# The layer norm ahead of the query and key products, by groups of four blocks

## The edit

The class `Norm` is no longer used. Each group of four blocks (the seventh has one) is normed by DVE alone in two parts, with one root on ACT between them. Groups 0 and 1 are normed first; the others at blocks 0, 2, 6, 10 and 14 of the loop over blocks, with the second part one block later. TensorE waits for one group at a time, GpSimd for the last variance.

```diff
-        norm = Norm(ph, g.x, g.h)
+        xc = [ph.sb(f"xc{i}", [B, 4, D]) for i in range(2)]
+        squares = ph.sb("squares", [B, 4, D])
+        m, var, r = (ph.sb(n, [B, NB]) for n in ("m", "var", "r"))
+        NG = len(GROUPS)
+        NORM_AT = {0 if k == 2 else 4 * k - 10: k for k in range(2, NG)}
...
         def _(pool):
-            norm.wait(pool)
+            pool.wait_ge(s_v, NG)
...
         def _(pe):
-            norm.wait(pe)
             def turn(k):
                 b0, n = GROUPS[k]
+                pe.wait_ge(s_h, k + 1)
                 if k >= 2:
                     moved(pe, k - 2)
...
         def _(a):
-            norm.scalar(a)
+            def norm_root(k):
+                b0, n = GROUPS[k]
+                a.wait_ge(s_v, k + 1)
+                a.activation(var[:, b0:b0 + n], var[:, b0:b0 + n], ACT.Sqrt).then_inc(s_sd, 1)
...
+            norm_root(0)
+            norm_root(1)
             move(0)
             for b in range(NB):
+                if b - 1 in NORM_AT:
+                    norm_root(NORM_AT[b - 1])
                 a.wait_ge(s_q, b + 1)
...
         def _(v):
-            norm.vector(v)
+            def norm_first(k):
+                b0, n = GROUPS[k]
+                at, mine, sq = slice(b0, b0 + n), xc[k % 2][:, 0:n, :], squares[:, 0:n, :]
+                do(v.tensor_reduce(m[:, at], g.x[:, at, :], AX.X, ALU.add))
+                do(v.tensor_scalar(m[:, at], m[:, at], -1.0 / D, None, ALU.mult))
+                if k >= 2:
+                    v.wait_ge(s_h, k - 1)
+                do(v.tensor_tensor(mine, g.x[:, at, :], bc(m[:, at], D), ALU.add))
+                do(v.tensor_tensor(sq, mine, mine, ALU.mult))
+                do(v.tensor_reduce(var[:, at], sq, AX.X, ALU.add))
+                v.tensor_scalar(var[:, at], var[:, at], 1.0 / D, EPS, ALU.mult, ALU.add).then_inc(s_v, 1)
+
+            def norm_second(k):
+                b0, n = GROUPS[k]
+                v.wait_ge(s_sd, k + 1)
+                do(v.reciprocal(r[:, b0:b0 + n], var[:, b0:b0 + n]))
+                for i in range(n):
+                    last = v.tensor_scalar(g.h[:, b0 + i, 0:D], xc[k % 2][:, i, :], r[:, b0 + i:b0 + i + 1], 0.0,
+                                           ALU.mult, ALU.max)
+                last.then_inc(s_h, 1)
+
+            norm_first(0)
+            norm_first(1)
+            norm_second(0)
+            norm_second(1)
             v.wait_ge(s_most, 2)
...
             for b in range(NB):
                 if b % 8 == 6 and b // 4 + 2 < len(GROUPS):
                     move(b // 4 + 2)
+                if b in NORM_AT:
+                    norm_first(NORM_AT[b])
+                if b - 1 in NORM_AT:
+                    norm_second(NORM_AT[b - 1])
                 v.wait_ge(s_n, b + 1)
                 do(v.reciprocal(inv[:, b, :], nrm[:, b, :]))
```

More of the change, by code:

```diff
@@ L434, in pool @@
         pool.wait_ge(self.s_rows, 48)
[L437 to L492, removed]
@@ L1301, in query_key_phase @@
         s_d = ph.sem("d")
-        norm = Norm(ph, g.x, g.h)
+        s_v = ph.sem("v")
+        s_sd = ph.sem("sd")
+        s_h = ph.sem("h")
+        xc = [ph.sb(f"xc{i}", [B, 4, D]) for i in range(2)]
[3 more added lines that the diff above has]
+        NORM_AT = {0 if k == 2 else 4 * k - 10: k for k in range(2, NG)}
         block = ph.ctx.enter_context(nc.Block())
```

## What the kernel has to compute

```python
def _layernorm(x, axis=-1, eps=1e-05):
    m = jnp.mean(x, axis=axis, keepdims=True)
    v = jnp.var(x, axis=axis, keepdims=True)
    return (x - m) / jnp.sqrt(v + eps)

h = jnp.maximum(_layernorm(x, axis=-1), 0.0)
x = x + _L2_gnn_ref(h, edge_index, L2_gnn_Wq_w, L2_gnn_Wq_b, L2_gnn_Wk_w, L2_gnn_Wk_b, L2_gnn_Wo_w, L2_gnn_Wo_b)
# the head of _L2_gnn_ref, with the h above as its x:
query = (x @ Wq_w + Wq_b).reshape(n, H, C)
key = (x @ Wk_w + Wk_b).reshape(n, H, C)
qs = query / jnp.linalg.norm(query, axis=2, keepdims=True)
ks = key / jnp.linalg.norm(key, axis=2, keepdims=True)
```

## Where the time went without the edit

| what | before |
|---|---|
| median of three runs (lowest, highest) | 3950.94 us (3950.0, 3952.35) |
| the profiled execution: its time, and its span | 3952.24 us, 3950.4 us |
| TensorE busy over the span | 3478.1 us (88%) |
| VectorE (DVE), ScalarE (ACT) busy | 1479.5 us (37%), 1274.2 us (32%) |
| mean granted TensorE clock (1 is full) | 0.972 |
| 1930.5 to 1947 us: PE, DVE, ACT busy; clock | 1.72, 13.32, 10.54 us of 16.5; 0.50 |
| 1955 to 1995 us: PE, DVE, ACT busy; clock | 40.00, 19.58, 20.76 us of 40; 0.81 |

### Its profile

One profiled execution on the slowest core, in us unless ns is written; L12 is line 12 of the kernel. 1 busy time (PEld: TensorE's weight loads), 2 busy tenths in 40 slices (PEclk: granted clock), 3 DMA queues, 4 the chain that ended last, 5 costly groups with the idle time before them and its releaser, 6 DMA issues. The chain is left out here.

```text
span 3950.4 us, 86286 instructions
## 1 busy us (share of the span) xinstructions
PE 3478.1 (88%) x24482; PEld 2400.3 (61%) x24483; DVE 1479.5 (37%) x4278; ACT 1274.2 (32%) x4012; POOL 851.3 (22%) x929
## 2 busy tenths in 40 slices
PE   5887778889998889989789999999978888888898
PEld 2344445566675344444369999999855555556665
DVE  6765556667672040000254211111332233333333
ACT  5555556677782040000243222112321111111111
POOL 2000000000002000000000000000237777777775
PEclk8999999999999999999799999999989999999999
DMA  2011111222338909789324322223423333333333
GB/s 63 0 48 48 48 64 64 80 96 96 107 102 208 232 20 233 192 193 231 96 71 122 96 81 72 80 72 93 113 55 80 79 78 79 78 79 78 79 78 73
DMA packets 120046, 381.34 MB, mean 97 GB/s; under 512 B 33166, under 2 KB 74620, under 8 KB 106026
## 3 DMA queue, kind: packets, MB, share of 16 engines
q1 hardware_dynamic: 90958, 324.81, 30.8%
q0 software_dynamic: 25664, 51.90, 6.0%
q10 hardware_dynamic: 3154, 1.60, 0.2%
HBM read 294.59 MB, written 83.62 MB: 96 GB/s over the span
## 5 line engine op out<-in xcount | busy, mean ns | idle before, releaser
L2256 POOL DMA_INDIRECT edge_rows<-src_table,src_idx x784 | 756.1, 964 | 239.6 <-issue 238.6
L677 ACT ACTIVATE build_scaled<-build_lanes,w 128x128 f32<-128x128 bf16 x1132 | 442.4, 405 | 399.2 <-DVE build_lanes L635 369.8
L635 DVE TENSOR_SCALAR build_lanes<-key_id,lane,one_w 128x128 f32<-128x128 f16 x1132 | 389.5, 344 | 374.4 <-PE build_ps L748 293.0
L748 PE MATMUL build_ps<-build_keys,build_scaled 128*128 128x300 bf16 (+1 forms) x2264 | 498.6, 303 | 26.4 <-ACT build_scaled L677 22.7
L740 PE MATMUL build_ps<-build_keys,build_lanes 128*128 128x300 bf16 (+1 forms) x1132 | 349.5, 309 | 145.3 <-DVE build_keys L637 122.8
L1095 PE MATMUL prop_ps<-prop_rows,y 125*128 125x500 f32 (+1 forms) x1050 | 410.9, 549 | 46.5 <-DMA prop_rows<-adj_rows 39.6
L637 DVE TENSOR_SCALAR build_keys<-key_id,key,win_base 128x300 bf16<-128x300 f16 (+1 forms) x1132 | 405.0, 358 | 0.0
L2403 ACT ACTIVATE edge_act<-edge_ps 128x512 f32<-128x512 f32 x196 | 117.1, 597 | 887.5 <-PE edge_ps L2360 887.5
L1095 PEld LDWEIGHTS prop_ps<-prop_rows,y 125*128 125x128 f32 x1050 | 189.3, 193 | 266.9 <-issue 196.9
L744 PE MATMUL build_ps<-build_keys,build_lanes 128*128 128x300 bf16 (+1 forms) x1132 | 341.4, 302 | 0.0
L740 PEld LDWEIGHTS build_ps<-build_keys,build_lanes 128*128 128x128 bf16 x1132 | 111.1, 98 | 310.7 <-DVE build_keys L637 283.3
(11 more groups left out here) (371 smaller groups left out, 4960.9 us busy)
## 6 DMA issues: line engine op xcount, KB each, us to landing
prop_rows<-adj_rows SPq DMA_DIRECT2D x85, 1367.2 KB
cnt_panels<-build_cnt SPq DMA_DIRECT2D x50, 683.6 KB
adj_rows<-build_adj_t SPq DMA_DIRECT2D x25, 1367.2 KB
n<-cnt_panels SPq DMA_DIRECT2D x40, 683.6 KB
orders_panel<-cnt_panels SPq DMA_DIRECT2D x40, 683.6 KB
edge_dst_row<-dst_rows SPq DMA_DIRECT2D x196, 125.0 KB
h<-cnt_panels SPq DMA_DIRECT2D x20, 683.6 KB
prop_rows<-adj_rows SPq DMA_DIRECT2D x85, 158.7 KB
```

Source lines behind the costliest of these rows:

```text
L635: v.tensor_scalar(lanes[s][:], g.key_id[:, 0:128], g.lane[:, at], g.one_w3[:, at], ALU.is_equal, ALU.mult).then_inc(s_lanes[s], 1)
L677: a.activation(scaled[s][:], half(lanes[s], 1), ACT.Copy, scale=g.w12[:, bass.ds(t, 1)]).then_inc(s_scaled[s], 1)
L748: last = pe.matmul(ps[:, weight_bank(j), 0:KW[j % 2]], half(scaled[s], i), keys[s][:, 0:KW[j % 2]], start=False, stop=False, skip_group_ch ...
L2256: pool.indirect_dma_start(rows[s][:, i, :], None, dr.table, bass.IndirectOffsetOnAxis(ap=g.src_idx[:, t:t + 1], axis=0)).then_inc(s_rows[s ...
```

## Forecast, written ahead of the run

TensorE was taken to bound the phase once the norm is done. Head 7.5, less 3.5 at the third group and 2.5 later, plus 1 for the clock: 2.5 us won, 3948.5 us, between 3944 and 3952.5.

## Measured

New time over old: 1.0069, so slower.

The change makes the kernel slower. Its median is 3979.11 us (9 runs) beside 3951.57 us (10 runs) of the kernel before on the same chip: ratio 1.0069, 95% interval 1.0057 to 1.0082. The profiled execution took 3964.62 us, span 3962.8 us, which is less than any of the nine compared ones (3968.85 to 3988.11 us).

What follows compares the result with a forecast made beforehand.

Steps and rivals of the forecast that it cites:

- The head: Start of the phase: first transposes 8 us earlier, first product, behind the second group, 7.5 us earlier; 7.5 us gained.
- The wait behind block 1: Third group's second part is queued on DVE behind block 0, so TensorE stands for about 3.5 us, given back.
- The later groups: Groups 4 and 5: blocks end about 3 us late, four banks absorb most of it; 2.5 us given back.
- The bias add: GpSimd's bias add comes later, hidden behind the last ten blocks; it has no term in the sum.
- The clock: Rise to 1.00 at 1962 instead of 1970 wins about 2 us, lost if the pause delays it; counted 1 us.
- the way to slower: The 3.5 us pause restarts the clock's wait, rise at 1974, DVE and ACT give back 5 us; ends 3954 us.

## Afterwards

### Why the prediction was wrong

Forecast: 3948.5 us, between 3944 and 3952.5, with "within 0.2%" at 0.88. Measured: 3979.11 us against 3951.57, ratio 1.0069 (1.0057 to 1.0082), and in a second comparison 1.0047 (1.0022 to 1.0072).

**The main cause.** TensorE, which bounds this phase, waits for groups of h that come late, and it works more of the phase at half clock. In the first pair of profiles the phase grows from 82.2 to 107.3 us: 7.4 us won at the head, 13.0 us lost in waits for h (3.32, 3.81 and 5.91 us), 19.8 us lost because the same 226 entries of TensorE work take 83.39 us at a mean clock of 0.60 instead of 63.57 us at 0.75. Of these 19.8 us, 13.2 come after the clock fell behind the second late wait and inside the third. The other 6.6 us come before any fall, because the first rise came 42.8 us after the first transposes instead of 24.8, and that delay is not explained. A second profile of each kernel gave 81.9 and 107.5 us, and the mean clock over whole executions was 0.970 in the ten runs of the change taken with the second, and 0.974 in thirteen of the kernel before beside them. It is the order of the work, not its amount: with the same instructions, each group normed some blocks earlier, the group's root behind the block's root on ACT, and the bias add behind the last h, the kernel took 3948.5 us, 0.9989 (0.9973 to 1.0005) of before.

**The head was right.** I forecast the first transposes 8 us earlier and the first product 7.5 us earlier, counted from the start of the phase; they came 7.5 and 7.4 us earlier. A first part took 3.2 us and not 2.8, too little to show.

**The wait behind block 1 was right.** I forecast about 3.5 us, since the third group's second part is queued on DVE behind the division of block 0; it was 3.32 us. With that group alone moved ahead of the loop over blocks this wait was gone, and the phase 3.1 us shorter.

**The later groups were wrong: the first step that failed.** I wrote that blocks would end about 3 us late and that "four banks absorb most of it", and charged 2.5 us for groups 4 and 5. Banks were the wrong thing to look at. TensorE needs h itself behind blocks 9, 13 and 17, and each group's h now hangs on a chain over three engines. DVE does its first part in 3.3 us. ACT waits 3.73 us for it with the next block's squares held back behind the group's root, and only behind these squares comes the root for DVE's division. Behind that division stands the second part. At full clock TensorE makes a block in 0.9 us, faster than this chain follows. There were 9.7 us of waits where I had put 2.5, 3.8 of them by the slow scaling that comes next. I had checked the chain for the third group only.

**The bias add was called hidden, and was not.** GpSimd's add waits for the last variance, so it starts just ahead of the last group's scaling on DVE. That one scaling took 4.04 us instead of 0.28 and ended with the add. With only the add moved behind the last h, it took 0.29 us, and the kernel took 3960.0 us, 1.0027 (1.0007 to 1.0046). The wait behind block 17 was gone in that profile, in part because TensorE came there later, at half clock: from the change's own times about 2 of the 5.91 us would be left. The Trainium skill, SBUF — State Buffer, section "Who interferes with whom", says that tensor_scalar on DVE can take a port pair that is shared with GpSimd, and that the one that comes second stands until the other's instruction is done. The trace agrees: add to 1997.24, scaling to 1997.31.

**The clock: the largest miss.** I had put it down as 1 us won, and it lost 19.8. I gave it 2 us either way, and even the way to slower ended at 3954 us, as I had it rise once, late, and never asked what a wait in mid-phase would do to it. It fell twice after its first rise, and was at 0.50 for the last 31 us. That idle time of TensorE brings such a fall is borne out by filling: with products whose results are not used ahead of the waits of groups 2, 5 and 6, and the last h as late as before, the clock stayed at 1.00 through the 6.0 us behind block 17, in which it fell in all three profiles that have this wait unfilled. The kernel took 3960.1 us, 1.0031 (1.0012 to 1.005). The time alone does not prove it, since this interval overlaps that of the change's second measurement.

**What stays open.** Why the clock's first rise came anywhere from 12.4 to 42.8 us after the first transposes: with the first late wait removed it still took 39.9 us, so a late rise does not need that wait. And why the clock fell, in one profile, 1.9 us behind a wait of only 1.23 us, with no group of h late. That profile, of the arrangement whose median equals that of before, shows a phase of 95.3 us and as much time lost to the clock as the change (83.20 us of work). It was the slowest of its ten runs; the mean clock of the other nine executions, with a median of 0.974 against its 0.970, says that most lost less, but not where. So the late groups are shown as the cause of the waits, and the order of the work as the cause of the loss; that the falls of the clock follow from the waits is borne out by four profiles at one place and not shown for the whole 19.8 us.

### What to carry to other kernels

When work is split and threaded between the steps of a pipeline, follow each piece to the instruction of the bounding engine that needs it, for every piece and at the fastest pace that this engine reaches, and not only to the buffers; the piece that is early while the pace is slow is the one that is late when it is fast. A root placed on a third engine ahead of the pipeline's own work holds that work back by the whole wait, 3.73 us here; placing it behind was tried only together with earlier groups and a later add, and that arrangement lost nothing. A gap on TensorE can cost more than its length where the clock falls with it: here 13.2 us of slower work came behind the falls, beside 13.0 us of gaps.

### What was not expected of the hardware

- The clock's first rise in this phase came 24.8 and 23.4 us after the first transposes in the two profiles of the kernel before, 42.8 and 28.4 us in the two of the change, and 26.9, 39.9, 12.4 and 24.9 us in the four variants, with or without a wait on the way (read from the granted clock in windows of 2 us). The time since the work began did not tell it.
- Once fallen it stayed at 0.50 for 34 us in one variant and for the last 47.6 us of the phase in another, with TensorE busy for 44.17 of these 47.6 us. The fall ahead of the second stretch came while TensorE was working, 1.9 us behind a wait of 1.23 us.
- A scaling of 125 x 128 float32 on DVE beside an add of 125 x 3200 float32 on GpSimd took 4.04 us instead of 0.28 us; it ended with the add. Divisions that read PSUM kept their 0.41 to 0.42 us beside the same add.
